# Eight transposes of the attention weights moved from behind the value products to directly behind the output products

## The diff under test

In slots that have both transposes and value products, the two `turn_attn` calls stand behind `weighted` and ahead of the query projection. In the slots without value products their place stays as it was. No instruction is added or dropped, and the orders of the other engines are not touched.

```diff
                 if exists(d) and (exists(u) or not exists(s)):
                     weighted(d)
+                if exists(t) and exists(u):
+                    turn_attn(t, 0)
+                    turn_attn(t, 1)
                 if exists(s):
                     project(s, QUERY)
                 if exists(d) and exists(s) and not exists(u):
                     weighted(d)
                 if exists(u):
                     values(u, 0)
-                if exists(t):
+                elif exists(t):
                     turn_attn(t, 0)
                     turn_attn(t, 1)
                 if exists(s):
                     project(s, KEY)
```

## The program it belongs to

```python
unary_weight = softmax(inputs @ unary_w.T + unary_b, axis=1).reshape(bs * n_head, -1, 1)
query = (inputs @ wq_w.T + wq_b).reshape(bs * n_head, -1, dph)
key   = (inputs @ wk_w.T + wk_b).reshape(bs * n_head, -1, dph)
value = (inputs @ wv_w.T + wv_b).reshape(bs * n_head, -1, dph)
mu_query = query - query.mean(axis=1, keepdims=True)
mu_key   = key - key.mean(axis=1, keepdims=True)
pair_weight = softmax(einsum("bnd,bmd->bnm", mu_query, mu_key) / sqrt(dph), axis=2)
output = ((unary_weight + pair_weight) @ value).reshape(bs, -1, attn_dim)
output = output + inputs @ res_w.T + res_b
```

## The kernel as it stood

| | before |
|---|---|
| time, median of 3 | 424.59 us |
| profiled execution | 424.59 us, span of its slowest core 422.8 us |
| TensorE matmul busy | 410.7 us, 97% |
| VectorE busy | 359.6 us, 85% |
| ScalarE busy | 298.9 us, 71% |
| GpSimd busy | 301.5 us, 71% |
| chain that ended last | PE 88%, DVE 5%, ACT 3%, POOL 2% |

### Its profile

One profiled execution on the slowest core, in us unless ns is written; L12 is line 12 of the kernel. 1 busy time (PEld: TensorE's weight loads), 2 busy tenths in 40 slices (PEclk: granted clock), 3 DMA queues, 4 the chain that ended last, 5 costly groups with the idle time before them and its releaser, 6 DMA issues.

```text
span 422.8 us, 13500 instructions; the slowest of 8 cores (419.7 to 422.8 us)
## 1 busy us (share of the span) xinstructions
PE 410.7 (97%) x4828; PEld 362.7 (86%) x4828; DVE 359.6 (85%) x818; ACT 298.9 (71%) x1342; POOL 301.5 (71%) x581
## 2 busy tenths in 40 slices
PE   8899999999999999999999999999999999999985
PEld 7776889898998989899899889989999898777874
DVE  1888888988899898998889889898889988677785
ACT  5845767866786686777678667767767866777883
POOL 5913878778768777877777787687778777666672
PEclk9999999999999999999999999999999999999999
DMA  7436666666655677656657756566765635455673
GB/s 183 130 85 162 151 168 160 188 162 182 184 145 164 175 194 177 168 152 172 173 166 198 175 161 191 150 161 168 199 176 162 166 91 138 127 149 152 144 188 118
DMA packets 104948, 68.26 MB, mean 161 GB/s; under 512 B 71857, under 2 KB 88498, under 8 KB 104882
## 3 DMA queue, kind: packets, MB, share of 16 engines
q1 hardware_dynamic: 104882, 67.40, 59.9%
HBM read 17.04 MB, written 16.78 MB: 80 GB/s over the span
## 4 chain that ended last, share of the span: by engine, by line
PE 88%; DVE 5%; ACT 3%; POOL 2%; issue 1%; DMA 1%; POOLq 0%; DVEq 0%; SPq 0%
PE s_banks L569 15%; PE o_bank L605 15%; PE t_banks L583 12%; PE qk_bank L544 9%; PE vru_banks L555 7%; PE qk_bank L545 6%; PE vru_banks L556 6%; PE qk_bank L546 6%; PE vru_banks L557 6%; ACT attn L338 3%; DVE vr L403 2%; POOL attn L282 1%; PE t_banks L530 1%; DVE neg_max L416 1%; DVE qk L387 1%
## 5 line engine op out<-in xcount | busy, mean ns | idle before, releaser
L282 POOL TENSOR_SCALAR attn<-attn,row_inv,unary 128x128 f32<-128x128 f32 x504 | 218.9, 451 | 99.0 <-DVE row_inv L422 99.0
L338 ACT ACTIVATE attn<-s_banks,neg_max 128x128 f32<-128x128 f32 x472 | 166.2, 378 | 94.7 <-DVE neg_max L416 93.8
L338 ACT ACTIVATION_READ_ACCUMULATOR attn<-s_banks,neg_max 128x1 f32 x472 | 102.3, 217 | 0.0
L387 DVE TENSOR_TENSOR qk<-qk_bank,offset 128x512 f32<-128x512 f32 x128 | 88.1, 688 | 14.2 <-PE qk_bank L546 5.5
L416 DVE TENSOR_REDUCE neg_max<-s_banks 128x4 f32<-128x512 f32 x118 | 75.9, 685 | 21.6 <-PE s_banks L569 21.6
L271 POOL TENSOR_TENSOR x_lo<-x_in,x_hi 128x512 fp32r<-128x512 f32 x64 | 81.6, 1279 | 14.8 <-ACT x_hi L314 14.8
L403 DVE TENSOR_TENSOR vr<-vru_banks,bvru 128x512 f32<-128x512 f32 x120 | 81.2, 677 | 4.5 <-PE vru_banks L557 3.1
L605 PE MATMUL o_bank<-v,attn_t 128*64 128x64 f32 x2048 | 73.8, 225 | 1.1 <-ACT attn_t L332 0.7
L605 PEld LDWEIGHTS o_bank<-v,attn_t 128*64 128x64 f32 x2048 | 65.0, 138 | 11.1 <-issue 4.6
L555 PE MATMUL vru_banks<-wvru_hi,x_lo 128*128 128x258 f32 x240 | 68.9, 287 | 2.1 <-DVE u_logit L409 1.4
L332 ACT COPY attn_t<-t_banks 128x512 f32<-128x512 f32 x123 | 68.4, 635 | 2.2 <-PE t_banks L583 2.2
(11 more groups left out here) (65 smaller groups left out, 438.7 us busy)
## 6 DMA issues: line engine op xcount, KB each, us to landing
x_in<-x SPq DMA_DIRECT2D x64, 256.0 KB, 3.2
qk<-qk SPq DMA_DIRECT2D x128, 128.0 KB, 2.9
v<-vr SPq DMA_DIRECT2D x128, 128.0 KB, 2.8
out<-o_sb SPq DMA_DIRECT2D x64, 256.0 KB, 2.7
wvru<-w_vru SPq DMA_DIRECT2D x1, 129.0 KB, 2.0
wqk<-w_qk SPq DMA_DIRECT2D x1, 128.0 KB, 4.0
b_row<-b_vru SPq DMA_DIRECT2D x1, 1.0 KB
bqk<-b_qk SPq DMA_DIRECT2D x1, 2.0 KB, 4.2
```

The lines of the kernel that those rows point to most:

```text
L282: last = nc.gpsimd.tensor_scalar(attn[:, c % ATTN_RING, g, b, :], attn[:, c % ATTN_RING, g, b, :], row_inv[:, c % ROW_RING, g, b:b + 1], u ...
L338: last = nc.scalar.activation(attn[:, c % ATTN_RING, g, b, :], score_banks(c)[:, g * BANK + b * N:g * BANK + (b + 1) * N], ACT.Exp, bias=n ...
L387: nc.vector.tensor_tensor(qk[:, s % QK_RING, which, :, 0:NH + 1:2, :].rearrange("p b g f -> p g b f"), qk_bank[:, :].rearrange("p (b g f) ...
```

## Forecast, written ahead of the run

The prediction took TensorE, 97% busy, to bound the kernel: 0.30 us of standing still less 0.05 us credit gives 0.25 us in 52 slots, 13 us, so 437 us, with a range of 429 to 445 us.

## Timing with the edit

Run time went up by 6.7%.

The kernel after takes 453.06 us (median of 4 runs) against 424.71 us for the kernel before beside it: 28 us more, a ratio of 1.0669 with a 95% interval of 1.0622 to 1.0715. The slowest core's span went from 422.8 to 451.1 us.

A forecast was written before the change was run, and what follows sets the result against it.

The forecast's parts named there:

- The key waits 0.30 us for the read of the query: TensorE between value pair and key: without the transposes it stands still 0.30 us a slot until VectorE has read the bank.
- The step that failed: Bank waits in a slot: only the query/key bank was counted, with TensorE standing still for 0.30 us.
- Up to 0.05 us a slot comes back where the 64-column output products end: Change from 64-column output products to full tiles: may cost transposes less than a projection, credited 0.05 us a slot.
- GpSimd's weights come just late; this asks for 0.1 to 0.2 us a slot, runs beside the key's wait, and the larger counts: Loop over GpSimd: weights end at about 210.16, output products at 210.09; 0.1 to 0.2 us a slot, not added.
- 13 us (forecast): Whole predicted loss: 0.30 - 0.05 = 0.25 us in each of 52 slots (s from 4 to 55).

## Review

### Why the prediction was right in its direction and too small in its size

**The main cause.** The transposes had covered VectorE's reading of PSUM banks; without them between two uses of the banks TensorE waits, and an ordinary slot takes 0.45 us more. TensorE fills two sets of PSUM banks, query/key and the value pairs, and each must be read by VectorE before it is filled again. In the kernel after, the key starts 1.25 us behind the start of the query's last product (219.64 to 220.89) and the second value pair 1.24 us behind the start of the first pair's last product (220.48 to 221.72), each soon after VectorE's read has ended (220.84 and 221.57). In the kernel before, TensorE's own work filled 1.75 us of the first stretch (204.52 to 206.27) and 1.69 us of the second:

```profile
205.35 0.28 PE L557 MATMUL vru_banks<-wvru_hi,x_hi 128*128 128x258 f32 x1
...
207.04 0.28 PE L555 MATMUL vru_banks<-wvru_hi,x_lo 128*128 128x258 f32 x1
```

The 0.80 us of transposes lay in both. Without them 0.95 and 0.89 us of work are left, so both stretches fall short, by 0.30 and 0.35 us. They overlap, and the key's wait lies in both, so the two do not add up: from the start of the query's last product to the second value pair it is 2.08 us (219.64 to 221.72) against 1.72 us of work (2.52 before, less 0.80). TensorE stands still for 0.36 us in each of the 52 slots that the change touches (s from 4 to 55); another 0.07 us goes to the product whose weights are then loaded late (0.19 us to its successor instead of 0.12). With 0.01 to 0.02 us of small differences an ordinary slot went from 6.08 to 6.53 us; 52 x 0.45 = 23.4 of the 28 us. With four of the eight transposes put back between the values and the key the slot was 6.09 us and the kernel took 430.2 us.

That one reader serves the two banks one after the other is hardly part of it. With VectorE's inverse moved out from between its two reads, the read of the values began 0.32 us behind the start of their last product instead of 0.36, and VectorE had needed 0.31 us where it stood idle for that product. So at most about 0.04 us of the second stretch is due to the read of the query; the slot stayed at 6.54 us.

**"The key waits 0.30 us for the read of the query": right.** From the first value product to the key were 1.01 us where 0.71 are work. The forecast put it together from 0.24 us by which the key could start before VectorE's read ends, and an estimated 0.06 us from that end to the key's first product. They came out as 0.25 us (219.88 + 0.71 = 220.59, against 220.84) and 0.05 us (220.84 to 220.89). That is 52 x 0.30 = 15.6 us.

**The step that failed: this was taken for the whole price of the banks.** The forecast set the time from product to overwriting against the reader for the query/key bank alone and put the wait of the value banks at nothing, without looking at them; they had lost the same 0.80 us of cover and fall short by more. Behind the late key the second value pair waits for the read of the first. In the kernel after this adds 0.14 us a slot, 52 x 0.14 = 7 us: 0.06 us until that pair starts (0.83 us behind the key instead of 0.77) and 0.08 in the pair itself (0.89 instead of 0.81). With the key in a bank of its own its wait vanished, and the kernel still took 451.2 us, for the second value pair then waited out the whole of it. The Trainium skill, in "Perfetto Trace Analysis", section "Matmuls", says that independent matmul groups should rotate through different PSUM banks, so that reading one overlaps the products of the next. This trace agrees as to the cause; the run with the key's own bank shows that one more bank at one of the two places that fall short brought nothing that its interval can tell (1.0612 to 1.068, against 1.0622 to 1.0715).

**A wait that the prediction did not see.** In the six slots where a span begins, the moved transposes write a bank in which the span's means still lie, and waited 0.60 us for VectorE to read them. With these six slots left in the old order the kernel took 446.5 us, 6.5 us less: 6 x 1.09 us, of which 0.45 is the common price and 0.64 this wait, 3.8 us in all. The wait stood in the transposes' own code, and the old place had hidden it.

**"Up to 0.05 us a slot comes back where the 64-column output products end": not so.** The transposes behind them took 0.84 us (218.25 to 219.09) instead of 0.80, and the query 0.79 us (219.09 to 219.88) instead of 0.82. Of the two, what stands there pays: the transposes lose 0.04 us and the query gains 0.03. Credited was 52 x 0.05 = 2.6 us.

**"GpSimd's weights come just late; this asks for 0.1 to 0.2 us a slot, runs beside the key's wait, and the larger counts": right.** The slot grew by 0.46 us and the weights were ready 0.26 us ahead, so that loop alone would have asked for 0.20 us. With the weights started 1.2 us earlier the slot stayed at 6.54 us and the kernel took 451.4 us.

The sum then reads 13 us (forecast) + 7 (second value pair) + 4 (start of a span) + 3 (no credit) = 27 of 28 us. The rest is about what two single slots show. The first one with moved transposes, s = 4, went from 5.32 to 6.40 us, 0.6 us more than the 0.45 of the others; there alone the transposes did wait for GpSimd, 0.89 us for its first weights. The slot s = 46 went from 6.09 to 6.89 us, 0.35 us more than the others: VectorE began its read of the query 0.36 us later than elsewhere. It did so in the kernel before too, where the transposes covered it; why it is late, no run shows.

### What to carry to other kernels

Work that stands between two uses of the same bank is cover for the reader of that bank; before it is moved, the distance from product to overwriting without it is set against the time until the reader is done, and for every bank whose two uses it separates, not only for the nearest. Where such stretches overlap, the wait is the larger shortfall and not the sum, and a cure for one of them alone (here a bank of its own for the key) can leave the whole wait. Here 0.35 us of transposes in the gap was just enough, and with nothing there a slot took 0.45 us more. The waits inside the moved work itself (here one slot in eight) are looked at in the place to which it goes.

### What the runs showed of the hardware that was not expected

- A wait of TensorE shows in full at the weight load and only in part at the matmul: for the key the weight-load rows have 19.6 us against 7.7 us of idle time in the page's row of the matmul (all of L544), since the record of the matmul ahead covers the start of the gap (0.28 us from 220.48, and the key at 220.89). For the second value pair most of it is even put down to "issue" (18.2 us), although it ends with VectorE's read.
- A wait costs more than its length: the first product behind the second value pair's wait took 0.36 us instead of 0.28 and held its successor back by 0.07 us, its weights not having been loaded ahead.
- The way of a bank from the start of its last product to the first product of its next filling took 1.25 us for the query (0.51 until VectorE's read began, 0.69 for the read, 0.05 until the key) and 1.24 us for the first value pair (0.36, 0.73 and 0.15). Of the 0.36 us, 0.32 stayed when the small inverse ahead of that read was moved away, and 0.31 passed even where VectorE had stood idle for the product.
